# Local attention: the mask products open the accumulation of both score blocks

**Profile.** The page is one execution under the profiler, slowest core; times in us unless marked ns, Lnnn a source line. Parts: engine busy times, 40 slices in busy tenths (PEclk is TensorE's granted clock), DMA queues, the critical chain, the costliest instruction groups (busy, mean ns, idle before and its releaser), DMA issues. The chain is left out here.

```text
span 2316.5 us, 79410 instructions
## 1 busy us (share of the span) xinstructions
PE 2114.6 (91%) x28692; PEld 1617.4 (70%) x28692; DVE 1606.0 (69%) x3862; ACT 1189.8 (51%) x2449; POOL 941.3 (41%) x1551
## 2 busy tenths in 40 slices
PE   5988888888875999999999979959999999999799
PEld 3555555555544777777777769937777777777698
DVE  3677777777744777777777758747777777777576
ACT  1566666666642444444444448624444444444486
POOL 1455555555533333333333305533333333333055
PEclk7899999999976999999999989969999999999899
DMA  4000000000001111111111101111111111111011
GB/s 145 2 1 0 0 0 0 0 0 0 0 1 30 30 28 27 27 27 27 27 27 27 25 24 34 36 33 30 28 27 27 27 27 27 27 27 28 20 34 38
DMA packets 68463, 54.96 MB, mean 24 GB/s; under 512 B 7520, under 2 KB 66320, under 8 KB 68240
## 3 DMA queue, kind: packets, MB, share of 16 engines
q1 hardware_dynamic: 68368, 53.69, 9.3%
HBM read 11.73 MB, written 8.39 MB: 9 GB/s over the span
## 5 line engine op out<-in xcount | busy, mean ns | idle before, releaser
L822 POOL TENSOR_TENSOR b_unit_all<-b_rot_c,b_rot_s 128x256 f32<-128x256 f32 x512 | 387.0, 776 | 793.4 <-DVE b_rot_s L1092 485.8
L1204 ACT ACTIVATE b_sq_all<-bank 128x512 f32<-128x512 f32 x256 | 152.9, 597 | 378.0 <-PE bank L874 378.0
L573 DVE TENSOR_REDUCE a_row_max<-quad 128x2 f32<-128x256 f32 (+1 forms) x512 | 261.2, 552 | 106.7 <-PE quad L429 103.4
L1091 DVE TENSOR_TENSOR b_rot_c<-bank,b_tab_c 128x512 f32<-128x512 f32 x256 | 176.7, 690 | 195.4 <-ACT b_sq_all L1204 190.7
L295 POOL TENSOR_SCALAR_AFFINE_SELECT a_probs<-a_probs 128x256 f32<-128x256 f32 x512 | 195.8, 406 | 267.5 <-ACT a_probs L702 265.9
L702 ACT ACTIVATE a_probs<-quad 128x768 f32<-128x768 f32 x256 | 207.4, 810 | 173.7 <-PE quad L441 152.3
L1055 DVE TENSOR_REDUCE b_row_max<-quad 128x4 f32<-128x512 f32 (+1 forms) x256 | 198.9, 819 | 112.7 <-PE quad L923 112.7
L1185 ACT ACTIVATE b_probs<-quad 128x1280 f32<-128x1280 f32 x128 | 158.2, 1236 | 108.5 <-PE quad L953 108.5
L872 PE MATMUL bank<-b_hT_hi,b_w_qk_hi 128*128 128x256 f32 x512 | 174.4, 341 | 38.2 <-DVE b_rot_s L1092 25.6
L1092 DVE TENSOR_TENSOR b_rot_s<-bank,b_tab_s 128x512 f32<-128x512 f32 x256 | 174.4, 681 | 0.0
L1108 DVE TENSOR_TENSOR b_heads<-b_unit_all,b_rep 128x512 f32<-128x512 f32 x256 | 164.4, 684 | 0.0
(11 more groups left out here) (181 smaller groups left out, 5701.2 us busy)
## 6 DMA issues: line engine op xcount, KB each, us to landing
b_rep<-b_rn SPq DMA_DIRECT2D x256, 128.0 KB, 2.6
out<-c_res SPq DMA_DIRECT2D x64, 128.0 KB, 1.8
xa<-L_attn_x_dram SPq DMA_DIRECT2D x32, 128.0 KB, 2.1
b_sq_all<-b_w_qk_dram SPq DMA_DIRECT2D x3, 512.0 KB, 3.5
a_sel_raw<-a_sel_dram SPq DMA_DIRECT2D x1, 1024.0 KB, 6.1
b_sq_all<-b_w_v_dram SPq DMA_DIRECT2D x3, 256.0 KB, 3.8
b_w_o<-b_w_o_dram SPq DMA_DIRECT2D x3, 256.0 KB, 3.7
c_w<-c_w_dram SPq DMA_DIRECT2D x2, 342.0 KB, 3.2
```

What stands on the lines that cost most here:

```text
L573: nc.vector.tensor_reduce(row_maxs[par][:, i, h:h + 2], pair_s[:, :, cols], AX.X, ALU.max).then_inc(max_set, 1)
L822: nc.gpsimd.tensor_tensor(g["unit"][u][:, half, :], g["rot_c"][u % 2][:, half, :], g["rot_s"][u % 2][:, 1 - half, :], ALU.add).then_inc(s_ ...
L1091: nc.vector.tensor_tensor(g["rot_c"][u % 2][:], src, g["tab_c"][:, u % 2], ALU.mult).then_inc(s_["rot"], 1)
L1204: nc.scalar.activation(g["sq"][u], bank_6[:].rearrange("p (a t) -> p a t", a=2), ACT.Square).then_inc(s_["squares"], 1)
```

**Old kernel.**

| | before |
|---|---|
| time, median of 3 runs | 2319.32 us (2311.63 to 2319.67) |
| profiled execution: time / span | 2318.14 us / 2316.5 us |
| mean granted TensorE clock | 0.954 of full |
| TensorE matmuls busy | 2114.6 us (91%) |
| VectorE busy | 1606.0 us (69%) |
| ScalarE busy | 1189.8 us (51%) |
| GpSimd busy | 941.3 us (41%) |

**Task.**

```python
sim = jnp.einsum('bhwid,bhwjd->bhwij', bq, bk)
mask = (i < j) | (i > j + WINDOW) | (j == -1)      # WINDOW = 64
sim = jnp.where(mask, -jnp.finfo(sim.dtype).max, sim)
attn = jax.nn.softmax(sim, axis=-1)
out = jnp.einsum('bhwij,bhwjd->bhwid', attn, bv)
```

**Modification.** In `score` the four mask products now come first, with start=True, and the strips of queries and keys accumulate on them; the last strip products carry stop=True. In `score_t` likewise: masks, strips, then maxima, the last of which carry stop=True. The number, shapes and types of the products are the same, and so are all waits.

```diff
@@ score
+                for j in range(4):
+                    nc.tensor.matmul(quad[:, j, 0:320], identb[:], g["mask_q"][:], start=True, stop=False, skip_group_check=True)
                 for half in range(2):
                     q, k = strips(s, group, par, 0, half), strips(s, group, par, 1, half)
                     for j in range(4):
-                        nc.tensor.matmul(quad[:, j, 0:128], q[j][:, 0:128], k[j][:, 0:128], start=(half == 0), stop=False,
+                        nc.tensor.matmul(quad[:, j, 0:128], q[j][:, 0:128], k[j][:, 0:128], start=False, stop=False,
                                          skip_group_check=True)
                     for j in range(4):
-                        nc.tensor.matmul(quad[:, j, 128:320], q[j][:, 128:256], k[j][:, 64:256], start=False, stop=False,
-                                         skip_group_check=True)
-                for j in range(4):
-                    last = nc.tensor.matmul(quad[:, j, 0:320], identb[:], g["mask_q"][:], start=False, stop=True,
-                                            skip_group_check=True)
+                        last = nc.tensor.matmul(quad[:, j, 128:320], q[j][:, 128:256], k[j][:, 64:256], start=False,
+                                                stop=(half == 1), skip_group_check=True)
                 last.then_inc(s_["s_mm"], 1)
@@ score_t
+                for j in range(4):
+                    nc.tensor.matmul(quad[:, j, 0:320], identb[:], g["mask_k"][:], start=True, stop=False, skip_group_check=True)
                 for half in range(2):
                     q, k = strips(s, group, par, 0, half), strips(s, group, par, 1, half)
                     for j in range(4):
-                        nc.tensor.matmul(quad[:, j, 0:192], k[j][:, 0:128], q[j][:, 0:192], start=(half == 0), stop=False,
+                        nc.tensor.matmul(quad[:, j, 0:192], k[j][:, 0:128], q[j][:, 0:192], start=False, stop=False,
                                          skip_group_check=True)
...
                 for j in range(4):
-                    nc.tensor.matmul(quad[:, j, 192:320], g["head_row"][r[j], group, :], nm[r[j], 128:256], start=False, stop=False,
-                                     skip_group_check=True)
-                for j in range(4):
-                    last = nc.tensor.matmul(quad[:, j, 0:320], identb[:], g["mask_k"][:], start=False, stop=True,
+                    last = nc.tensor.matmul(quad[:, j, 192:320], g["head_row"][r[j], group, :], nm[r[j], 128:256], start=False, stop=True,
                                             skip_group_check=True)
                 last.then_inc(s_["p_mm"], 1)
```

**After the run.** New time over old: 1.0057, so slower.

| | before | after |
|---|---|---|
| time, median of 5 runs | 2319.67 us (2311.63 to 2320.20) | 2331.44 us (2329.91 to 2333.45) |
| ratio, 95% interval | | 1.0057 (1.0039 to 1.0074) |
| span of the profiled execution | 2316.5 us | 2328.3 us |
| mean granted TensorE clock | 0.954 | 0.956 |

The account below looks back on a forecast made before the run. TensorE, busy 91% of the span, was taken as the bound. Up to 7.7 us for one transposed block, perhaps as much for the second and none for the others gave 0 to 15 us, likeliest 6: 2325 us, range 2308 to 2340.

Parts of the forecast that it names:

- within 0.5%: Outcome class for the whole kernel's time: changed by no more than 0.5% either way, chance 0.47.
- TensorE bounds the stage; the order of its products counts: Steady local attention: TensorE, busy 91% of the span, hardly waits, so its own time for the new order counts.
- Up to 0.12 us lost in front of the projection: First projection behind transposed scores: wide weights load less hidden behind strips, losing up to 0.12 us, 7.7 us in all.
- The second transposed block "may lose as much": Transposed scores followed by the output projection: may lose as much as the other block, up to 7.7 us.
- 64 times: Count of places in front of the first projection, each losing up to 0.12 us, 7.7 us together.
- Nothing lost in the plain scores: Two score blocks followed by a bf16 transposition or narrow weights: no loss.
- Entering the strips at the same price, from projections or from masks: Start of strips in each block: entering from full-array work or masks costs the same, so no difference.
- The other engines' waits don't move: VectorE and ScalarE get the blocks at the same moment as before, so their waits shouldn't move.
- The way to the faster side: Leaving strips costs more at masks; masks pack gaplessly: 0.1 us saved in 256 blocks, 2294 us; chance over 0.5% faster 0.20.

**Why the prediction was right, and where its sum was too small.**

The time of 2331.44 us lies in the predicted range of 2308 to 2340 us, on the slower side of the forecast of 2325 us; the likeliest class was "within 0.5%", and the ratio came out at 1.0057 (1.0039 to 1.0074), just beyond it.

- **The main cause.** With the masks first, the transposed scores end in strips (products of 6 or 32 rows, each in its own strip of the array), and a product of 128 rows with 32-bit weights follows them directly. Its weight load takes 0.19 us and begins together with the product (both at 893.60 us) instead of ahead of it. With the masks last, their bf16 load of 0.10 us stood there, and the 32-bit load went by under the masks. The loss is 0.12 us around the block in front of the query and key projection and 0.11 us in the output projection behind the other block, once each in a period. That this place is the cause is shown by the runs; that it is the load, and its width, is a reading of the traces. With the transposed scores alone changed the kernel took 2331.41 us, the whole loss; with the plain scores alone changed 2319.39 us (kernel before beside them: 2318.07 us), none. With the change complete but one of the four mask products of 320 columns put last in the transposed scores it took 2321.24 us (ratio 1.0005, 0.9995 to 1.0014), 3.2 us by the medians and none that can be told from zero; with 16 columns of it last, 2333.93 us (1.0059, 1.0041 to 1.0078), all of it again.
- **TensorE bounds the stage; the order of its products counts.** Right. It was busy 10.6 us longer with the same products, in a span 11.8 us longer. A period grew from 19.63 to 19.85 us, by 0.22 us, in the mean of the 27 steady periods of a layer.
- **Up to 0.12 us lost in front of the projection.** Right in mechanism, and in size partly by luck. The forecast was 0.42 us from the last strips to the second product, as in the first attention stage, where strips already come last; it was 0.39 us, and with 0.30 us before (without the masks) that is 0.09 us. The other 0.03 us of the block's 0.12 us (2.44 us before, 2.56 us after) came in front of its first strips, where the forecast had put nothing.
- **The second transposed block "may lose as much".** This is the term that was mis-sized. It loses 0.11 us, so it should have been counted in full; the bounds of 0 to 15 us held, but the likeliest value of 6 us was less than one block alone (7.7 us). Two blocks in all 64 periods would be 15 us; the loss showed in 54 periods only, at 0.22 us each, 11.9 us, and 11.8 us were measured by the medians. So "64 times" was somewhat too much, and the second block counted for far too little. The reason to expect it was there: that projection also loads 32-bit weights of 128 rows.
- **Nothing lost in the plain scores.** Right: 2.08 and 3.01 us in both kernels, 2.28 and 2.29 us with one product more behind the first of them, and ratio 1.0005 (0.9994 to 1.0016) with these alone changed. A bf16 transposition or 32-column weights follow there.
- **Entering the strips at the same price, from projections or from masks.** Right within 0.03 us: a gap of 0.10 us from the projection to the strips before (0.21 us from start to start, 0.11 us of it the 256 columns), and after it 0.12 us from masks to strips (0.65 us for four masks of 0.133 us) and 0.01 us from the projection to the masks. In the plain blocks these 0.03 us are saved again behind the strips, where the masks had stood (from the last group of strips to the first product behind them it was 1.00 us, 0.53 us of it the masks, and is 0.44 us without them).
- **The other engines' waits don't move.** Nearly right where they wait for the blocks: VectorE waited 112.7 us for the plain scores before and 114.1 us after, ScalarE 108.5 and 103.4 us for the transposed ones. Elsewhere they wait longer, as TensorE is slower: ScalarE 395.3 instead of 378.0 us for the projections. That costs nothing, since TensorE bounds the stage.
- **The way to the faster side**, that masks behind full-array work save 0.1 us a block, didn't happen. In the plain scores, which have the masks there too, nothing was saved.

**What to carry to other kernels.**

When products in an accumulation are reordered where TensorE is the bottleneck, look at the pairs that become neighbours, and above all at what follows the last strip. A 32-bit load of 128 rows (0.19 us) directly behind strips cost 0.11 to 0.12 us a place here; with a bf16 product of 320 columns, needed anyway, put between them nearly all of it was gone, and one such product was enough. Compare blocks over the same two products and go one group beyond, because the lost time can be recorded inside the next group: the output projection began on time and took 2.05 instead of 1.95 us.

**What the runs showed that was not expected.**

With a short bf16 product between strips and projection (16 columns of one mask put last), the two loads of 128 rows were recorded as beginning together (896.84 us both, 0.10 and 0.20 us long), where I had expected one after the other. So the short product neither helped nor cost much: 0.40 us from the last strips to the second projection product (897.08 - 896.68), against 0.39 us without it.

Strips aren't the only place of this kind. Behind products with weights of 32 columns (L968) the first projection load begins with its product too, in the kernel before as in all others: the load begins at 899.26 us, the product at 899.27 us and the next one at 899.49 us, 0.22 us later, where it is 0.12 us inside the projection. The change left this place as it was.
